# A per-token shift that goes to the score matrix in one SBUF-to-SBUF transfer

## The chip, the cores and the metric

One core of one Trainium2 chip runs the kernel. The metric is the device time of one execution in microseconds (us); lower is better.

## What is computed

One block of cross-attention with its feed-forward part. There are 32 batches of 256 tokens with 256 channels, 77 context rows per batch, 16 heads of 16 channels, and a mask that takes context rows out. Cut to what matters:

```python
xq  = layer_norm(x, qn_w, qn_b);  ctx = layer_norm(context, cn_w, cn_b)
q   = (xq @ q_w).reshape(B, N, H, D)
k,v = split((ctx @ kv_w).reshape(B, M, 2, H, D))
attn = einsum('bnhd,bmhd->bhnm', q, k) * scale
attn = softmax(where(mask, -finfo.max, attn))
x = x + einsum('bhnm,bmhd->bnhd', attn, v) @ proj_w + proj_b
h = layer_norm(x, n2_w, n2_b)
return x + gelu(h @ fc1_w + fc1_b) @ fc2_w + fc2_b
```

## The kernel before

The kernel is written engine by engine, with semaphores; there is no scheduler. Two batches make a pair (512 tokens), 16 pairs in all, and the `body` of each engine does pass j: the attention and the first feed-forward product of pair j, the second feed-forward product of pair j−1, and the preparation of pair j+1. Two passes at each end are written out, the ones between run in a loop. Every product of float32 is three products of a high and a low part; `cT_hi`, `cT_lo`, `xT_hi`, `xT_lo`, `g_hi`, `g_lo` and the like are these parts.

**The shift.** The softmax needs, for each token and head, a value that is subtracted from its scores. TensorE computes masked scores for the maxima (`maxima`, L904, which read QR and KR) and VectorE takes their maximum (`row_max`, L661) into `shift`, one row per token of a group of 128. `shifts` (L669) turns the maxima into what is subtracted, and writes a further column that is 1 for a token with any context row left ("living") and 0 else. TensorE transposes `shift` (`shift_transpose`, L922), ScalarE copies the result out of PSUM (`shift_rows`, L499) into `shiftT`, which lies in the memory of `cT_lo`, and `spread_shift` (L256) brings it into two rows (partitions) of QM: row SHIFT holds 8192 values, 512 tokens for each head, and row ALIVE holds the row of living tokens, repeated for each head. QM is the matrix that `scores` (L926) multiplies with KM; its other rows are the mask and the parts of q.

`spread_shift` has three transfers on SP's queue: 68 rows of 512 bytes from `shiftT` to `sd` in DRAM; then, after a wait for it, 64 of the rows from `sd` to row SHIFT; and the 17th group of four, repeated 16 times, to row ALIVE. In the first pass ScalarE's queue issues them.

**Around it on each engine.** On SP, `spread_shift` is followed by `load_xin` (L278), the load of x for the residual. GpSimd waits for that load in the next pass and adds two rows of biases to the two xin buffers, one after the other (`add_proj_b` L421 and `add_fc2_b` L426). At that time VectorE ends the feed-forward part (`g_high` L721, a cast, and `g_low` L725 of the last groups), splits cT and xT of pair j+1 into parts (L625 and L635, from PSUM), and then does the last `g_low` of pair j, which stands behind these splits, and `k_low` (L642). TensorE transposes cT and xT, does the first two scores, and goes on to `k_proj` (L883) and `q_proj` (L898), which wait for the splits. The parts of k and q go to DRAM and come back as KR and QR for the maxima of the next pair and as KM and QM for its scores.

`o_tok` is the memory of attention's output in token order (`o_tokens`, L675) and of the normalised h (`hn`) after it, until `hT` (L958) has transposed h.

At the start TensorE waits for the first shift's store before eight warming products (`keep_warm`, L1045 to L1047).

Of the kernel before, what the change touches and what calls it, by code (L numbers as in the profile page):

```python
# [9 lines left out]
def xattn_block(nc, x, ctx, maskT, qn_w, qn_b, cn_w, cn_b, n2_w, n2_b, q_w, kv_w, proj_w, proj_b,  # L10
                fc1_w, fc1_b, fc2_w, fc2_b, out):
    F32 = mybir.dt.float32
    F32R = mybir.dt.float32r
    ALU = mybir.AluOpType
    ACT = mybir.ActivationFunctionType
# [5 lines left out]
    H, D = 16, 16  # L21
    P = 128
# [4 lines left out]
    GONE = -float(2 ** 99)  # L27
    NB = 2
    PAIRS = B // NB
    TT = NB * N // P  # L30
    TB = N // P
    KC = C // P
# [5 lines left out]
    SHIFT = M + QROWS  # L38
    ALIVE = SHIFT + 1
    SROWS = ALIVE + 1  # L40
# [9 lines left out]
    with es:  # L50
        def sb(name, shape, dt=F32):
            return es.enter_context(nc.sbuf_tensor(name, shape, dt))

        def sem(name):
            return es.enter_context(nc.semaphore(name))
# [11 lines left out]
        ident = sb("ident", [P, P])  # L67
# [15 lines left out]
        o_tok = sb("o_tok", [P, 2, G * N // 32, 32])  # L83
# [3 lines left out]
        cT_hi, cT_lo = sb("cT_hi", [P, KC, NB * MX], F32R), sb("cT_lo", [P, KC, NB * MX], F32R)  # L87
# [6 lines left out]
        QM = sb("QM", [SROWS, H, TN], F32R)  # L94
        KM = sb("KM", [SROWS, H, NB, MX], F32R)
        KR = sb("KR", [RROWS, H, NB, MX], F32R)
        V = sb("V", [MX, NB, H, E])
        shift = sb("shift", [P, H + 1, TT])
        shiftT = cT_lo[0:(H + 1) * TT].rearrange("p k n -> p (k n)")[:, 0:P]
        QR = sb("QR", [RROWS, RG, TN], F32R)  # L100
        probs = sb("probs", [MX, NSLOT, 4, N])
        o_inv = sb("o_inv", [P, 2, G * N // 32, 1])
# [14 lines left out]

        qd = nc.dram_tensor("qd", [2, H * D, TN], F32, kind="Internal").ap()
        kd = nc.dram_tensor("kd", [2, H * D, NB * MX], F32, kind="Internal").ap()
        sd = nc.dram_tensor("sd", [(H + 1) * TT, P], F32, kind="Internal").ap()  # L120

        ST = [es.enter_context(nc.psum_tensor(f"ST{k}", [P, 512], F32)) for k in range(2)]
        F = [es.enter_context(nc.psum_tensor(f"F{k}", [P, 512], F32)) for k in range(2)]
# [9 lines left out]
        SHT = A[1]  # L133
# [54 lines left out]
        shift_done = sem("shift_done")  # L188
        shiftT_mm = sem("shiftT_mm")
        shiftT_done = sem("shiftT_done")  # L190
        shift_stored = sem("shift_stored")
        shift_loaded = sem("shift_loaded")
        s_mm = sem("s_mm")
        exp_done = sem("exp_done")
# [14 lines left out]
        hT_mm = sem("hT_mm")  # L209
# [45 lines left out]

        def spread_shift(eng, j):  # L256
            eng.wait_ge(shiftT_done, j + 1)
            eng.dma_start(sd, shiftT.bitcast(F32)).then_inc(shift_stored, 16)
            eng.wait_ge(shift_stored, 16 * (j + 1))
            eng.dma_start(QM[SHIFT:ALIVE].bitcast(F32).rearrange("o h (t p) -> o (h t) p", p=P),  # L260
                          sd[0:H * TT].unsqueeze(0)).then_inc(shift_loaded, 16)
            eng.dma_start(QM[ALIVE:SROWS].bitcast(F32).rearrange("o h (t p) -> o h t p", p=P),
                          sd[H * TT:].unsqueeze(0).unsqueeze(0).to_broadcast([1, H, TT, P])).then_inc(shift_loaded, 16)

        block = es.enter_context(nc.Block())

# [1 line left out]
        def _(sp):  # L268
# [78 lines left out]
            def body(j, par, mlp, prep, ahead):  # L347
                if ahead:
                    load_ctx(j + 2)
                    load_xa(j + 2)  # L350
                if prep:
                    store_k(j + 1)
                    store_q(j + 1, 0)
                    gather_k_for_maxima(sp, j + 1)
                    store_q(j + 1, 1)
                    gather_q_for_maxima(j + 1)
                    gather_k_for_scores(sp, j + 1)
                    gather_q_for_scores(j + 1)
                if mlp:
                    store(j - 1, 1 - par, 0)  # L360
                if ahead:
                    load_mask(j + 2)
                if mlp:
                    store(j - 1, 1 - par, 1)
                if prep:
                    spread_shift(sp, j + 1)
                    load_xin(j + 1, 1 - par)
# [94 lines left out]
        def _(act):  # L462
# [35 lines left out]

            def shift_rows(j):  # L499
                act.wait_ge(shiftT_mm, j + 1)  # L500
                act.wait_ge(shift_stored, 16 * j)
                act.activation(shiftT, SHT[0:(H + 1) * TT, 0:P], ACT.Copy).then_inc(shiftT_done, 1)

            def exp(j, p):
                quad = p // 2
# [48 lines left out]
            for n in range(8):  # L554
                mlp_weight_high(n)
            mask_for_scores(0)
            shift_rows(0)
            spread_shift(act, 0)

            def body(j, par, mlp, prep, ahead):  # L560
                for p in range(PB):
                    exp(j, p)
                    if prep and p == 3:
                        k_high(j + 1)
                    if prep and p == 5:
                        q_high(j + 1, 0)
                    if prep and p == 9:
                        q_high(j + 1, 1)
                high_o(j, 0, j + 2 if prep else j + 1)
                if prep:  # L570
                    mask_for_maxima(j + 1)
                high_o(j, 1, j + 2 if prep else j + 1)
                if prep:
                    mask_for_scores(j + 1)
                hT_high(j, 0)
                hT_high(j, 1)

                act.activation(warm[:], eps[:, 0:1], ACT.Gelu)
                act.wait_ge(setup_done, ALL_READY)
                act.wait_ge(setup2_done, 4)  # L580
                gelu(j, 0)
                gelu(j, 1)
                for k in range(2, HC):
                    gelu(j, k)
                    if prep and k == 2:
                        shift_rows(j + 1)
                if prep:
                    act.activation(warm[:], eps[:, 0:1], ACT.Exp)
# [3 lines left out]
        def _(dve):  # L592
            def low(dst, src, hi):
                return dve.tensor_tensor(dst, src, hi.bitcast(F32), ALU.subtract)  # L594
# [29 lines left out]

            def cT_split(j):  # L625
                dve.wait_ge(cT_mm, j + 1)
                dve.wait_ge(shift_stored, 16 * j)
                per_batch = cT_cols.rearrange("p k (b m) -> p (k b) m", m=MX)
                dve.tensor_reduce(per_batch[:, :, M:MX], per_batch[:, :, 0:M], X, ALU.add).then_inc(c_sum_done, 1)
                dve.wait_ge(c_sum_done, j + 1)  # L630
                dve.tensor_copy(cT_hi[:], cT_cols).then_inc(cT_hi_done, 1)
                dve.wait_ge(cT_hi_done, j + 1)
                low(cT_lo[:], cT_cols, cT_hi[:]).then_inc(cT_lo_done, 1)
# [34 lines left out]

            def shifts(j):  # L669
                dve.wait_ge(max_done, RBANKS * (j + 1))  # L670
                dve.tensor_scalar(shift[:, H], shift[:, 0], GONE, None, ALU.is_gt).then_inc(shift_done, 1)
                dve.wait_ge(shift_done, 2 * j + 1)
                dve.tensor_scalar(shift[:, 0:H], shift[:, 0:H], FLOOR, -1.0, ALU.max, ALU.mult).then_inc(shift_done, 1)

            def o_tokens(j, b):  # L675
                dve.wait_ge(o_mix_done, NB * j + b)
                dve.wait_ge(hT_mm, KC * j)
                for qq in range(2):
                    dve.wait_ge(pv_mm, NB * QUADS * j + QUADS * b + 2 * qq + 2)
                    dve.transpose(o_tok[:, qq].rearrange("p n e -> p (n e)"), A[2 * b + qq][:]).then_inc(o_tok_done, 1)  # L680
                dve.wait_ge(o_tok_done, 2 * (NB * j + b + 1))
                dve.reciprocal(o_inv[:], o_tok[:, :, :, D:D + 1]).then_inc(o_inv_done, 1)
# [109 lines left out]
            def body(j, par, mlp, prep, ahead):  # L792
                if prep:
                    cT_split(j + 1)
                    xT_split(j + 1, 1)
                    xT_split(j + 1, 0)
# [64 lines left out]
        def _(pe):  # L861
# [59 lines left out]

            def shift_transpose(j):  # L922
                pe.wait_ge(shift_done, 2 * (j + 1))
                pe.transpose(SHT[0:(H + 1) * TT, 0:P], shift[:].rearrange("p h t -> p (h t)"), ident[:]).then_inc(shiftT_mm, 1)

            def scores(j, p):  # L926
                b, hp = divmod(p, H // 2)
                if p < 2:
                    pe.wait_ge(mask_qk, MASK_PARTS * (j + 1))
                    pe.wait_ge(qm_loaded, QM_LOADS * (j + 1))  # L930
                    pe.wait_ge(shift_loaded, 32 * (j + 1))
                else:
                    pe.wait_ge(exp_done, PB * j + p - 1)
                for i in range(2):
                    h = 2 * hp + i
                    last = pe.matmul(ST[p % 2][0:MX, i * N:(i + 1) * N], KM[:, h, b], QM[:, h, b * N:(b + 1) * N],  # L936
                                     start=True, stop=True)
                last.then_inc(s_mm, 1)
# [68 lines left out]
            def keep_warm(bank, n):  # L1007

                for _ in range(n):
                    pe.matmul(bank[:], kvw_hi[:, 0, 0:P], kvw_hi[:, 0], start=True, stop=True)  # L1010
# [32 lines left out]
                maxima(0, r)  # L1043
            shift_transpose(0)
            pe.wait_ge(setup_done, ALL_READY)  # L1045
            pe.wait_ge(shift_stored, 16)
            keep_warm(F[0], 8)  # L1047

            def body(j, par, mlp, prep, ahead):
# [149 lines left out]
```

## Time and profile before

| | |
|---|---|
| median of 3 runs | 800.75 us (799.76 to 800.93) |
| the profiled execution | 797.48 us, span 795.7 us |
| TensorE matmul busy | 754.7 us (95%) |
| VectorE busy | 625.4 us (79%) |
| ScalarE busy | 562.9 us (71%) |
| GpSimd busy | 181.0 us (23%) |
| transfers | 100.47 MB, mean 126 GB/s |

The span is from the first to the last instruction; the execution's own time has some 2 us more around it. PE is TensorE's matmul, PEld its weight load, DVE VectorE, ACT ScalarE, POOL GpSimd, SP the engine that issues most transfers; a q behind a name (SPq) is the engine's queue of instructions. Matmuls are pipelined and their ends are modelled, so PE reads fuller than it is.

### The profile page before, as it was taken

To read this page: it belongs to the slowest core of one execution; us is meant where nothing else is said; L and a number is where in the kernel's file an instruction comes from. 1 tells how busy PE (TensorE), PEld (TensorE's weight loads), DVE (VectorE), ACT (ScalarE), POOL (GpSimd) and SP (SyncE) were. 2 spreads that over 40 slices of the span, in tenths; PEclk is the share of its full clock that TensorE was granted. 3 is DMA by queue.
4 is the path that set the end of the run, shared out by engine and by line. 5 is a ranking of instruction groups with operands and counts; after the bars stand their busy time and mean duration, and the time that the engine had idled before them with its cause. 6 is when DMAs were issued, how large, how long until landed. Compare 5 with 4: busy or idle time off the path is not lost.

```text
span 795.7 us, 16998 instructions
## 1 busy us (share of the span) xinstructions
PE 754.7 (95%) x5615; PEld 636.0 (80%) x5615; DVE 625.4 (79%) x1379; ACT 562.9 (71%) x781; POOL 181.0 (23%) x185
## 2 busy tenths in 40 slices
PE   6748899999999999999999999999999999999998
PEld 6736779788787979788797978879797888878687
DVE  5737788888888888888888798888888888877453
ACT  4618777777867777786767777776777778676732
POOL 3312032222203222220312222030222222031230
PEclk9769999999999999999999999999999999999999
DMA  8777659394775939486684939667593957639100
GB/s 242 151 113 152 93 154 137 117 146 111 150 120 144 130 122 144 104 162 116 146 120 141 134 109 158 127 134 112 151 147 109 142 120 151 116 106 135 32 28 26
DMA packets 89478, 100.47 MB, mean 126 GB/s; under 512 B 9060, under 2 KB 63576, under 8 KB 89432
## 3 DMA queue, kind: packets, MB, share of 16 engines
q1 hardware_dynamic: 88694, 99.55, 65.0%
q10 hardware_dynamic: 754, 0.53, 0.3%
q8 instruction: 17, 0.28, 0.2%
q14 instruction: 13, 0.11, 0.1%
HBM read 69.22 MB, written 30.83 MB: 126 GB/s over the span
## 4 chain that ended last, share of the span: by engine, by line
PE 54%; DMA 17%; DVE 11%; issue 10%; SPq 4%; ACT 2%; POOL 1%; ACTq 0%; DVEq 0%; POOLq 0%
PE A L866 17%; PE F L866 11%; DMA QR<-qd 7%; PE F L990 4%; PE F L992 4%; PE F L991 4%; PE ST L918 4%; DMA kd<-k_lo 3%; DMA qd<-q_lo 3%; DVE g_lo L594 3%; PE ST L936 3%; PE A L945 3%; DVE xT_hi L638 2%; SPq L247 2%; PE A L961 2%
## 5 line engine op out<-in xcount | busy, mean ns | idle before, releaser
L508 ACT ACTIVATE probs<-ST 78x512 f32<-78x512 f32 x256 | 137.7, 588 | 61.2 <-PE ST L936 57.9
L990 PE MATMUL F<-w_hi,g_hi 128*128 128x256 f32 x480 | 138.5, 289 | 0.0
L594 DVE TENSOR_TENSOR g_lo<-g_f,g_hi 128x512 fp32r<-128x512 f32 x128 | 111.1, 868 | 32.9 <-ACT g_hi L542 30.1
L992 PE MATMUL F<-w_hi,g_lo 128*128 128x256 f32 x480 | 133.9, 279 | 0.0
L991 PE MATMUL F<-w_lo,g_hi 128*128 128x256 f32 x480 | 133.8, 279 | 0.0
L528 ACT ACTIVATE QM<-mask_u 77x2048 fp32r<-77x2048 uint8 x64 | 116.9, 1897 | 0.0
L423 POOL TENSOR_TENSOR xin<-xin,projb 128x1024 f32<-128x1024 f32 x16 | 38.2, 2390 | 317.9 <-DMA xin<-in_x 317.9
L936 PE MATMUL ST<-QM,KM 127*78 127x256 f32 x512 | 93.2, 294 | 5.4 <-ACT probs L508 2.2
L990 PEld LDWEIGHTS F<-w_hi,g_hi 128*128 128x128 f32 x480 | 90.3, 188 | 6.2 <-issue 6.2
L991 PEld LDWEIGHTS F<-w_lo,g_hi 128*128 128x128 f32 x480 | 90.5, 189 | 0.0
L936 PEld LDWEIGHTS ST<-QM,KM 127*78 127x78 f32 x512 | 58.9, 146 | 39.6 <-ACT probs L508 25.9
L992 PEld LDWEIGHTS F<-w_hi,g_lo 128*128 128x128 f32 x480 | 90.1, 188 | 0.0
L434 POOL TENSOR_TENSOR oT_lo<-g_f,oT_hi 128x512 fp32r<-128x512 f32 x32 | 41.3, 1290 | 204.9 <-ACT oT_hi L515 204.9
L666 DVE TENSOR_REDUCE shift<-ST 128x6 f32<-128x462 f32 (+1 forms) x128 | 67.6, 570 | 17.8 <-PE ST L918 16.7
L945 PE MATMUL A<-probs,V 78*32 78x256 f32 x1024 | 68.7, 385 | 0.4 <-ACT probs L508 0.4
L540 ACT ACTIVATE g_f<-F,bias 128x512 f32<-128x512 f32 x64 | 44.2, 690 | 34.1 <-issue 20.2
L533 ACT ACTIVATE xT_hi<-A 128x512 fp32r<-128x512 f32 x32 | 17.4, 596 | 63.8 <-PE A L961 63.8
L680 DVE STREAM_TRANSPOSE o_tok<-A 128x512 f32<-128x512 f32 x64 | 43.3, 694 | 21.2 <-PE A L945 21.2
L540 ACT ACTIVATE g_f<-A,bias 128x512 f32<-128x512 f32 x64 | 44.1, 689 | 20.2 <-PE A L866 14.4
L918 PE MATMUL ST<-KR,QR 125*128 125x234 f32 (+1 forms) x256 | 42.7, 281 | 11.6 <-DMA QR<-qd 6.5
L866 PE MATMUL F<-xT_hi,w_hi 128*128 128x512 f32 x128 | 52.5, 410 | 0.3 <-DVE xT_lo L594 0.3
L866 PE MATMUL A<-xT_hi,w_hi 128*128 128x512 f32 x128 | 52.0, 406 | 0.0
(168 smaller groups left out, 1859.4 us busy)
## 6 DMA issues: line engine op xcount, KB each, us to landing
QM<-qd SPq DMA_DIRECT2D x48, 512.0 KB, 14.4
xa<-in_x SPq DMA_DIRECT2D x16, 512.0 KB, 3.9
qd<-q_hi SPq DMA_DIRECT2D x32, 256.0 KB, 2.3
qd<-q_lo SPq DMA_DIRECT2D x32, 256.0 KB, 2.3
xin<-in_x SPq DMA_DIRECT2D x16, 512.0 KB, 5.2
QR<-qd SPq DMA_DIRECT2D x16, 480.0 KB, 5.2
out<-xin SPq DMA_DIRECT2D x30, 256.0 KB, 7.3
KM<-kd SPq DMA_DIRECT2D x48, 156.0 KB, 6.8
```

Of the source, the lines that this page charges most:

```text
L508: act.activation(probs[:, quad % NSLOT, 2 * (p % 2):2 * (p % 2) + 2], ST[p % 2][0:MX].rearrange("p (h n) -> p h n", n=N), ACT.Exp, scale=S ...
L528: act.activation(QM[0:M, heads], mask_u8[:].rearrange("p b n -> p (b n)").unsqueeze(1).to_broadcast([M, H // MASK_PARTS, TN]), ACT.Copy).t ...
L540: act.activation(g_f[k % 2][:], FC1[k % 4][:], ACT.Gelu, bias=b1).then_inc(gelu_done, 1)
L594: return dve.tensor_tensor(dst, src, hi.bitcast(F32), ALU.subtract)
L666: dve.tensor_reduce(shift[:, 6 * c:6 * c + n, t], max_bank(r)[:, 0:n * MX].rearrange("p (h m) -> p h m", m=MX)[:, :, 0:M], X, ALU.max).the ...
L866: last = pe.matmul(dst, a, b, start=(n == 0), stop=(n == 3 * len(terms) - 1))
L918: last = pe.matmul(max_bank(r)[:, 3 * half * MX:(3 * half + n) * MX].rearrange("p (h m) -> p h m", m=MX), QR[:, 2 * c + half, tok], KR[:, ...
L936: last = pe.matmul(ST[p % 2][0:MX, i * N:(i + 1) * N], KM[:, h, b], QM[:, h, b * N:(b + 1) * N], start=True, stop=True)
L945: last = pe.matmul(A[2 * b + qq][32 * i:32 * (i + 1), g * N:(g + 1) * N], V[:, b, 4 * q + i], probs[:, quad % NSLOT, i], start=True, stop= ...
L990: pe.matmul(dst, g_hi[:, k, tok], w2_hi[:, k], start=(k == 0), stop=False)
L991: pe.matmul(dst, g_hi[:, k, tok], w2_lo[:, k], start=False, stop=False)
L992: last = pe.matmul(dst, g_lo[:, k, tok], w2_hi[:, k], start=False, stop=(k == HC - 1))
```

## The change

The shift is brought from SBUF to SBUF in one transfer of 128 rows of 512 bytes: 64 of them fill row SHIFT and 64 fill row ALIVE. So that there are 64 rows for ALIVE, `shift` has 32 columns per group instead of 17, and VectorE writes the living tokens for all 16 heads from a broadcast of head 0. The copied tile `shiftT` lies in the memory of `o_tok`, not of `cT_lo`, and `sd` and its semaphore are gone. ScalarE's copy then waits for the transpositions of h (long done) and not for the store; VectorE's split of cT loses its wait, and its transposition of o waits for the shift's transfer. At the start the warming products wait for ScalarE's copy and not for the store.

```diff
-        shift = sb("shift", [P, H + 1, TT])
-        shiftT = cT_lo[0:(H + 1) * TT].rearrange("p k n -> p (k n)")[:, 0:P]
+        shift = sb("shift", [P, 2 * H, TT])
+        shiftT = o_tok[:].rearrange("p q n e -> p (q n e)")[:, 0:P]
...
             eng.wait_ge(shiftT_done, j + 1)
-            eng.dma_start(sd, shiftT.bitcast(F32)).then_inc(shift_stored, 16)
-            eng.wait_ge(shift_stored, 16 * (j + 1))
-            eng.dma_start(QM[SHIFT:ALIVE].bitcast(F32).rearrange("o h (t p) -> o (h t) p", p=P),
-                          sd[0:H * TT].unsqueeze(0)).then_inc(shift_loaded, 16)
-            eng.dma_start(QM[ALIVE:SROWS].bitcast(F32).rearrange("o h (t p) -> o h t p", p=P),
-                          sd[H * TT:].unsqueeze(0).unsqueeze(0).to_broadcast([1, H, TT, P])).then_inc(shift_loaded, 16)
+            eng.dma_start(QM[SHIFT:SROWS].bitcast(F32).rearrange("o h (t p) -> o (h t) p", p=P), shiftT).then_inc(shift_loaded, 16)
...
                 act.wait_ge(shiftT_mm, j + 1)
-                act.wait_ge(shift_stored, 16 * j)
-                act.activation(shiftT, SHT[0:(H + 1) * TT, 0:P], ACT.Copy).then_inc(shiftT_done, 1)
+                act.wait_ge(hT_mm, KC * j)
+                act.activation(shiftT, SHT[0:2 * H * TT, 0:P], ACT.Copy).then_inc(shiftT_done, 1)
...
                 dve.wait_ge(cT_mm, j + 1)
-                dve.wait_ge(shift_stored, 16 * j)
...
-                dve.tensor_scalar(shift[:, H], shift[:, 0], GONE, None, ALU.is_gt).then_inc(shift_done, 1)
+                dve.tensor_scalar(shift[:, H:], shift[:, 0:1].to_broadcast([P, H, TT]), GONE, None, ALU.is_gt).then_inc(shift_done, 1)
...
                 dve.wait_ge(hT_mm, KC * j)
+                dve.wait_ge(shift_loaded, 16 * (j + 1))
...
-                pe.transpose(SHT[0:(H + 1) * TT, 0:P], shift[:].rearrange("p h t -> p (h t)"), ident[:]).then_inc(shiftT_mm, 1)
+                pe.transpose(SHT[0:2 * H * TT, 0:P], shift[:].rearrange("p h t -> p (h t)"), ident[:]).then_inc(shiftT_mm, 1)
...
-                    pe.wait_ge(shift_loaded, 32 * (j + 1))
+                    pe.wait_ge(shift_loaded, 16 * (j + 1))
...
             pe.wait_ge(setup_done, ALL_READY)
-            pe.wait_ge(shift_stored, 16)
+            pe.wait_ge(shiftT_done, 1)
             keep_warm(F[0], 8)
```

On SP's queue the shift's piece is followed by the load of xin. Before, at the end of a pass:

```order
L258 DMA sd<-cT_lo 68x128 [waits shiftT_done]
L260 DMA QM<-sd 1x8192 [waits shift_stored]
L262 DMA QM<-sd 1x16x512
L282 DMA xin<-in_x 128x4x256 [waits y_stored]
L288 DMA cn<-in_ctx 77x2x256 [waits cT_mm]
```

And now:

```order
L256 DMA QM<-o_tok 2x64x128 [waits shiftT_done]
L275 DMA xin<-in_x 128x4x256 [waits y_stored]
L281 DMA cn<-in_ctx 77x2x256 [waits cT_mm]
L269 DMA xa<-in_x 128x4x256 [waits xT_mm]
L292 DMA kd<-k_hi 128x2x156 [waits k_lo_done]
```

Two issues and one wait ahead of the load of xin are gone; the issue that is left writes two rows of 64 pieces.

## Rows read from the trace of the kernel before

**Rows 1.** The page, busy us (share of the span) and instructions, TensorE's line.
```profile
PE   754.7 (95%) x5615; PEld 636.0 (80%) x5615; DVE 625.4 (79%) x1379; ACT 562.9 (71%) x781; POOL 181.0 (23%) x185
```

**Rows 2.** TensorE's waits: engine line waited for: total us, times, longest us.
```profile
PE ST L918 <- DMA QR<-qd: 6.5, 10, 1.6
...
PE ST L936 <- DMA QM<-sd: 1.9, 6, 0.5
```

**Rows 3.** Timeline of ScalarE, 366 to 378: start us, us, line, op, out<-in [idle<-releaser].
```profile
369.34 0.27 ACT L502 ACTIVATE cT_lo<-A 68x128 fp32r<-68x128 f32 x1
...
376.03 1.28 ACT L588 ACT_TABLE_LOAD   x1
```

**Rows 4.** Timeline of SP's queue in the same pass: each issue with its duration.
```profile
369.63 0.26 SPq L258 DMA_DIRECT2D sd<-cT_lo  x1
...
371.59 0.56 SPq L262 DMA_DIRECT2D QM<-sd  x1
372.44 0.40 SPq L282 DMA_DIRECT2D xin<-in_x  x1
```

**Rows 5.** Transfers, 370.3 to 371.0, then 372.1 to 372.2: packets, MB, share of 16 engines.
```profile
q1 hardware_dynamic: 72, 0.03, 17.9%
...
q1 hardware_dynamic: 1, 0.03, 210.9%
```

**Rows 6.** The page, transfers: issues, KB each, median us from issue to landing.
```profile
xa<-in_x SPq DMA_DIRECT2D x16, 512.0 KB, 3.9
...
xin<-in_x SPq DMA_DIRECT2D x16, 512.0 KB, 5.2
```

**Rows 7.** Timeline of GpSimd in the same pass.
```profile
377.98 2.39 POOL L423 TENSOR_TENSOR xin<-xin,projb 128x1024 f32<-128x1024 f32 x1 [20.71 <-DMA xin<-in_x]
380.32 2.39 POOL L428 TENSOR_TENSOR xin<-xin,fc2b 128x1024 f32<-128x1024 f32 x1
```

**Rows 8.** Timeline of VectorE in the same pass.
```profile
375.17 0.69 DVE L594 TENSOR_TENSOR g_lo<-g_f,g_hi 128x512 fp32r<-128x512 f32 x1
376.04 0.43 DVE L723 CAST g_hi<-g_f 128x512 fp32r<-128x512 f32 x1 [0.18 <-ACT g_f L540]
376.38 0.48 DVE L629 TENSOR_REDUCE A<-A 128x4 f32<-128x308 f32 x1
...
379.13 0.68 DVE L638 CAST xT_hi<-A 128x512 fp32r<-128x512 f32 x1
379.85 0.69 DVE L594 TENSOR_TENSOR xT_lo<-A,xT_hi 128x512 fp32r<-128x512 f32 x1
380.46 2.80 DVE L594 TENSOR_TENSOR g_lo<-g_f,g_hi 128x512 fp32r<-128x512 f32 x1
```

**Rows 9.** The same two steps where they lie closest, then farthest: ScalarE's copy, GpSimd's add.
```profile
139.46 0.27 ACT L502 ACTIVATE cT_lo<-A 68x128 fp32r<-68x128 f32 x1
...
146.93 2.39 POOL L423 TENSOR_TENSOR xin<-xin,projb 128x1024 f32<-128x1024 f32 x1 [19.36 <-DMA xin<-in_x]
...
598.62 0.27 ACT L502 ACTIVATE cT_lo<-A 68x128 fp32r<-68x128 f32 x1
...
607.41 2.40 POOL L423 TENSOR_TENSOR xin<-xin,projb 128x1024 f32<-128x1024 f32 x1 [20.87 <-DMA xin<-in_x]
```

**Rows 10.** Timeline of TensorE, 374.9 to 384: the first product on xT.
```profile
380.61 0.48 PE L866 MATMUL A<-xT_hi,qw_hi 128*128 128x512 f32 x1
```

**Rows 11.** The chain that ended last, 25 to 70: start us, us, what.
```profile
43.83 8.81 DMA sd<-cT_lo
...
52.77 3.41 PE F L1010 x8
...
57.33 0.26 PE ST L936 x2
```

**Rows 12.** Windows: start:end, us, busy (x) of PE PEld DVE ACT POOL, PEclk, DMA share, GB/s.
```profile
52.70:55.60 2.90, 2.83 (x7) 2.28 (x8) 0.00 (x0) 0.00 (x0) 2.17 (x1) 0.50 0.08 22
55.70:60.00 4.30, 3.82 (x31) 3.17 (x31) 3.37 (x7) 2.16 (x4) 0.00 (x0) 1.00 0.41 121
```

More of the change, by code:

```diff
@@ L119, in xattn_block @@
         kd = nc.dram_tensor("kd", [2, H * D, NB * MX], F32, kind="Internal").ap()
-        sd = nc.dram_tensor("sd", [(H + 1) * TT, P], F32, kind="Internal").ap()
         ST = [es.enter_context(nc.psum_tensor(f"ST{k}", [P, 512], F32)) for k in range(2)]
@@ L190, in xattn_block @@
         shiftT_done = sem("shiftT_done")
-        shift_stored = sem("shift_stored")
         shift_loaded = sem("shift_loaded")
```

## The prediction

> **What bounds the kernel now.** I read the page's busy shares first: TensorE is busy 754.7 us of the span [rows 1], so whatever does not reach its queue costs nothing. Then the waits of TensorE, to see what this change can touch: it waits 1.9 us in all for the shift's transfer (six times, 0.5 us at most) and 6.5 us for QR, which the maxima read [rows 2]. So the removed round trip through DRAM is worth little at the place where it is waited for. Third, the timeline of one pass, engine by engine, since the transfer stands ahead of another one in SP's queue. I count from the end of ScalarE's copy of the shift, 369.61 us (369.34 + 0.27) [rows 3], and call it zero.
>
> In that pass SP issues the store at 0.02, the two loads end at 2.54, and the load of xin is issued at 2.83 [rows 4]. The store's 72 packets lie between 0.7 and 1.4 and take 17.9% of 16 engines over 0.7 us, so 2.0 us of one engine, 29 ns for a row of 512 bytes; the 32 KB of the first load are a single packet that begins between 2.49 and 2.59 and holds one engine for 3.4 us (210.9% of 16 engines over 0.1 us) [rows 5]. The load of xin has its piece on that engine too: it takes 5.2 us where the equally large load of xa takes 3.9 [rows 6]. GpSimd adds to xin as soon as it has landed, at 8.37, and adds twice, 2.39 us each [rows 7]. Now VectorE: its last g_lo of the pass asks at 10.85, takes 2.80 us where the others take 0.69, and ends 0.55 after the second add ends (13.65 against 13.10) [rows 7, 8]. The timelines of all fourteen such passes show it held in this way, and only this one: the operations between, which read PSUM, run beside the adds at 0.68 to 0.69 [rows 8]. So VectorE's operation on two SBUF tensors and GpSimd's add exclude each other, and whoever is first goes first. What is ahead of the adds today is the pair of g_lo at 5.56 and the cast of g_hi at 6.43, which ends at 6.86 [rows 8]. The adds begin between 7.20 and 8.52 after the copy over the fourteen passes, first and last of them in [rows 9]. They miss the cast by 0.34 us at the least.
>
> **What the change does to each step.**
>
> *The wait of the scores.* One hop in place of two brings the shift 1 to 2 us earlier, more than any wait for it. Its gain has an upper bound of 1.9 us [rows 2] and a lower one of nothing: ScalarE reloads its table until 377.31 in the pass shown [rows 3], and the exponentials of the early scores can't start before. I take −0.8.
>
> *The load of xin.* The new transfer has three dimensions as the second load has, so I give its issue 0.56 us [rows 4]; the xin load is then issued at about 0.7, 2.1 earlier. It lands when its slowest engine is done, and that is one that carried the shift. The shift's first packet comes 0.7 after the store's issue today [rows 5], and 0.3 later with the longer issue, so at 1.1 instead of 2.54, 1.45 earlier. How long two rows of 32 KB in 128 pieces take no row shows. Fast end: 64 pieces on each of two engines at 29 ns, 1.9 us. Slow end: 3.4 us, as the row takes today [rows 5]. Today 64 KB go to the same two partitions as well, so I take a value near the slow end, 3.2 us. The adds then begin about 1.45 to 1.65 earlier: at 5.6 to 7.0 instead of 7.2 to 8.5 [rows 9]. The cast asks at 6.43. Six of the fourteen adds begin before 7.88 today and nine before 8.13, so that six to nine would come ahead of it. I take seven.
>
> *A pass in which they collide.* The add holds from about 6.3 to 8.7. The cast ends some 0.3 later (as g_lo does 0.55 after, and the cast is 0.26 shorter [rows 8]), at 9.0 instead of 6.86. VectorE's splits of cT and xT follow without a gap and shift by the same 2.1: xT's end at 10.93 becomes 13.0, and the first product on it, which TensorE starts at 11.0 [rows 8, 10], waits 2.0. 
>
> The Trainium skill, SBUF — State Buffer, section "Who interferes with whom", says that casts in a two-port mode and operations with two SBUF inputs contend with GpSimd for one pair of ports, by an exclusive lock for the whole instruction. The trace agrees for two inputs (2.80 us against 0.69) and has no such case for the cast. By the rule the sum stands as below; if the trace's one kind were all, the collisions would cost nothing and the sum would be that of the first rival.
>
> *A pass in which they don't.* The adds end 1.45 earlier, g_lo is held that much less, and K's store and QR's load follow earlier. The bound is the 6.5 us of waits for QR over the passes [rows 2]. I take −0.35 a pass.
>
> *The start.* The first store waits 8.81 us behind the loads of QM; eight warming products come after it and take 3.41 us; the scores follow at 57.33 [rows 11]. Without the second hop the scores could begin 1.5 to 2.5 us earlier. But the warming products now wait for the copy, so they run nine microseconds before and TensorE then stands idle again. Today they run at a granted clock of 0.50 (1.2 GHz), and what follows runs at 1.00 (2.4 GHz) [rows 12]. If the first products run at the low level, they cost about as much as the hop saves. I take +0.3, bounds −2.5 and +5.
>
> *The rest.* The row of living tokens has 64 columns instead of 4: the next operation, of 64 columns, takes 26 ns longer than today's with 4, so 16 times 26 ns, 0.4 us. The wider weight load of the transposition is hidden under the product ahead. ScalarE's copy has the same columns. VectorE's new wait for the shift before o's transposition is met by then, since the attention that it reads comes after the scores. I take +0.4, bounds 0 and 1.5.
>
> Sum: −0.8 + 7 × 1.5 − 7 × 0.35 + 0.3 + 0.4 = +8.0 us. The profiled execution took 797.48 us, so it would take 805.5; the median of the runs is 800.75, and against it I forecast **808.5 us**.
>
> **The rivals.**
>
> *The add comes behind the cast in every pass.* The two engines need 3.4 us or more, or the cast isn't held. For it: the slow end is what a row shows, and no row shows a cast that is held. Against: even at the slow end six adds come out ahead of the cast. Price: −0.8 − 14 × 0.35 + 0.7 = −5.0, 795.7 us. This is the side opposite to the forecast.
>
> *The add comes ahead of the cast in every pass.* Two engines share what one does today, and the transfer takes 2.4 to 2.9 us; the adds begin 2 to 2.4 earlier, between 4.9 and 6.5. Price: 14 × 1.5 − 0.8 + 0.7 = +20.9, 821.7 us. The Trainium skill, SBUF — State Buffer, section "Door 1: the DMA port swizzle", gives one port's partitions about 27 GB/s, by which 64 KB take an estimated 2.4 us; the trace's row runs at 9.7 GB/s, with other loads beside it.
>
> *The add comes ahead of the last g_lo before it as well.* At the fast end, 1.9 us, the adds begin 2.95 earlier, between 4.3 and 5.6, ahead of g_lo at 5.56. The first add then holds g_lo and the second the cast, some 4 us in place of 2.1, 3.5 us a pass: 14 × 3.5 − 0.1 = +48.9, 849.7 us.
>
> *The shift is no earlier.* If rows of 512 bytes into one partition are so slow that the engines end where they do today, nothing moves: 800 to 802 us.
>
> **How the numbers follow.** Some passes collide and some don't: 0.40, and its own range is 801 to 817. None: 0.30. All: 0.14. Two operations held: 0.08. No earlier: 0.08. A measurement of this kernel can tell about 0.2%, 1.6 us, from no change. Faster is the rival with none and a little of the forecast's low end, 0.33; the same is the last rival and some more of that end, 0.11; slower is the rest, 0.56. The range leaves out the 849.7 and the outer parts of its neighbours: 794 to 825.
>
> **What would show it.** In the changed profile: one issue of QM<-o_tok of about 0.56 us and xin's load 0.7 us after the copy; GpSimd's first add at 5.6 to 7.0; the cast of g_hi with a maximum of about 2.5 us in place of 0.43 in the passes that collide, TensorE's product on xT waiting 2 us there, and the last g_lo at 0.69; in the other passes g_lo at about 1.4 to 2. No wait of the scores for the transfer after the first pass. I am wrong if the casts stay at 0.43 everywhere, or if the adds begin where they do today; wrong in size if TensorE recovers the wait later in the pass.

## The result, and the profile after

The changed kernel takes 812.79 us (median of 4 runs, 809.89 to 815.21) against 800.84 us of the kernel before (the three runs shown above and one of 805.30). The ratio is 1.0135, with a 95% interval of 1.0095 to 1.0175: slower, as forecast, and by 12.0 us where 8.0 were forecast. Medians and ranges here count every execution, ratios leave out those that took over 1.5% more than the fastest of their kernel. The profiled execution is the slowest of the four, 815.21 us with a span of 813.2; the profiled execution before, 797.48 us, is faster than all four of its kernel and has a span of 795.7. The 17.5 us between the two spans are what the rows below divide up.

First the page's busy times and TensorE's waits after (engine, line, what was waited for: total us, times, longest us).

```profile
PE 766.8 (94%) x5615; PEld 644.1 (79%) x5615; DVE 625.0 (77%) x1379; ACT 562.2 (69%) x781; POOL 183.7 (23%) x185
```
```profile
PE A L859 <- DVE cT_lo L587: 9.5, 9, 1.2
PE ST L929 <- DMA QM<-o_tok: 7.1, 1, 7.1
...
PE A L859 <- DVE xT_lo L587: 4.9, 8, 0.6
...
PE ST L911 <- DMA QR<-qd: 1.7, 3, 0.7
```

Against [rows 1, 2]: the scores wait for the shift only once, at the start, and the wait for QR has fallen from 6.5 to 1.7 us. In their place stand two waits that were hardly there: nine times for cT_lo and eight times for xT_lo, 14.4 us.

One of the nine passes, after its copy, which ends at 378.58 us; SP's queue, GpSimd, VectorE and TensorE in this order.

```profile
378.61 0.62 SPq L256 DMA_DIRECT2D QM<-o_tok  x1
379.53 0.39 SPq L275 DMA_DIRECT2D xin<-in_x  x1
```
```profile
384.80 2.38 POOL L416 TENSOR_TENSOR xin<-xin,projb 128x1024 f32<-128x1024 f32 x1 [18.55 <-DMA xin<-in_x]
387.13 2.55 POOL L421 TENSOR_TENSOR xin<-xin,fc2b 128x1024 f32<-128x1024 f32 x1
```
```profile
383.61 0.43 DVE L716 CAST g_hi<-g_f 128x512 fp32r<-128x512 f32 x1
...
385.02 2.44 DVE L716 CAST g_hi<-g_f 128x512 fp32r<-128x512 f32 x1 [0.18 <-ACT g_f L533]
387.38 0.47 DVE L621 TENSOR_REDUCE A<-A 128x4 f32<-128x308 f32 x1
...
391.45 0.68 DVE L587 TENSOR_TENSOR g_lo<-g_f,g_hi 128x512 fp32r<-128x512 f32 x1
```
```profile
388.94 0.34 PE L859 MATMUL A<-cT_hi,kvw_hi 128*128 128x156 f32 x1 [0.96 <-DVE cT_lo L587]
391.59 0.50 PE L859 MATMUL A<-xT_hi,qw_hi 128*128 128x512 f32 x1 [0.61 <-DVE xT_lo L587]
```

The first add begins at 6.2 us after the copy instead of 8.37 in [rows 7]. It is 0.22 us ahead of the last cast, and the cast takes 2.44 us instead of 0.43 [rows 8]: it ends when the add has ended. All that VectorE does next is late by two microseconds, and TensorE waits for it at its first product on cT and again at its first on xT. The second add overlaps the end of the cast and takes 2.55 us instead of 2.39. The last g_lo, which took 2.80 us, now takes 0.68. The cast just before, at 383.61, has no add beside it and takes 0.43.

And a pass that isn't held, whose copy ends at 471.66: GpSimd's add, then VectorE's cast and last g_lo.

```profile
478.20 2.56 POOL L416 TENSOR_TENSOR xin<-xin,projb 128x1024 f32<-128x1024 f32 x1 [18.89 <-DMA xin<-in_x]
```
```profile
478.08 0.43 DVE L716 CAST g_hi<-g_f 128x512 fp32r<-128x512 f32 x1 [0.18 <-ACT g_f L533]
...
482.50 1.17 DVE L587 TENSOR_TENSOR g_lo<-g_f,g_hi 128x512 fp32r<-128x512 f32 x1
```

Here the add is 0.12 us behind the cast, and it is the add that is stretched, to 2.56 us. So 0.3 us decide between a pass of 45.5 us and one of 47.5.

Where the 17.5 us lie is read from ScalarE's copies, one a pass: first the line in the kernel before, then after (duration min/median/max, first and last start). The second copy begins at 94.22 before and at 95.97 after.

```profile
L502 ACT ACTIVATE cT_lo<-A x16: 266/266/273, 43.5 to 736.3; 68x128 fp32r<-68x128 f32 x16
```
```profile
L495 ACT ACTIVATE o_tok<-A x16: 276/277/278, 43.5 to 753.8; 128x128 f32<-128x128 f32 x16
```

To the second copy 1.75 us are lost, between the second and the last (fourteen passes) 15.8, and after that nothing. Pass by pass, each against the same pass of before, the nine held ones lose 16.7 us, 1.86 each, and the five others gain 0.9.

The start, in windows (start:end, us, busy (x) of PE PEld DVE ACT POOL, PEclk, DMA share, GB/s):

```profile
43.90:47.90 4.00, 3.93 (x12) 3.08 (x13) 1.01 (x4) 0.00 (x0) 0.00 (x0) 0.50 1.09 130
48.00:51.30 3.30, 1.03 (x10) 0.79 (x8) 3.01 (x6) 0.00 (x0) 0.00 (x0) 1.00 1.11 202
51.40:55.90 4.50, 0.00 (x0) 0.00 (x0) 0.92 (x2) 0.00 (x0) 2.34 (x1) 0.50 0.68 146
56.10:64.90 8.80, 8.48 (x34) 6.81 (x38) 0.66 (x2) 4.02 (x9) 0.00 (x0) 0.50 0.14 42
65.10:70.00 4.90, 4.83 (x50) 3.01 (x42) 3.42 (x15) 3.21 (x7) 0.00 (x0) 1.00 0.46 143
```

The warming products run from 44 us, and a few transpositions behind them end at 49.0. TensorE then has nothing to do until the shift lands at 56.0, and its first scores and projections run at a granted clock of 0.50, the lower level of 1.2 GHz, until 65.0. Before, the clock stood at 1.00 from 55.7 on [rows 12].

### The profile page after: what moved, and what is told of

Read it like the earlier page. It is cut to its first block, busy times and chain, and to the rows that moved or that the text cites. A ratio compares the mean times of both kernels' runs of the same rounds, so it can differ in the third digit from the quotient of the medians.

```text
span 813.2 us, 16964 instructions
## 1 busy us (share of the span) xinstructions
PE 766.8 (94%) x5615; PEld 644.1 (79%) x5615; DVE 625.0 (77%) x1379; ACT 562.2 (69%) x781; POOL 183.7 (23%) x185
## 4 chain that ended last, share of the span: by engine, by line
PE 78%; DVE 8%; DMA 6%; issue 4%; ACT 2%; SPq 1%; ACTq 0%; POOL 0%; DVEq 0%; POOLq 0%
PE A L859 24%; PE F L859 14%; PE A L938 7%; PE ST L929 6%; PE F L983 6%; PE F L984 6%; PE F L985 6%; PE ST L911 3%; DMA QR<-qd 2%; PE A L954 2%; PE A L911 2%; DVE g_hi L716 2%; DVE xT_hi L630 2%; DMA QM<-o_tok 1%; DMA qd<-q_lo 1%
## 5 line engine op out<-in xcount | busy, mean ns | idle before, releaser
L587 DVE TENSOR_TENSOR g_lo<-g_f,g_hi 128x512 fp32r<-128x512 f32 x128 | 92.4, 722 | 33.0 <-ACT g_hi L535 30.2
L929 PE MATMUL ST<-QM,KM 127*78 127x256 f32 x512 | 96.7, 301 | 11.0 <-DMA QM<-o_tok 7.1
L929 PEld LDWEIGHTS ST<-QM,KM 127*78 127x78 f32 x512 | 60.7, 151 | 46.0 <-ACT probs L501 30.0
L658 DVE TENSOR_REDUCE shift<-ST 128x6 f32<-128x462 f32 (+1 forms) x128 | 67.7, 570 | 17.1 <-PE ST L911 15.8
L533 ACT ACTIVATE g_f<-A,bias 128x512 f32<-128x512 f32 x64 | 44.1, 690 | 20.1 <-PE A L859 14.4
L859 PE MATMUL A<-xT_hi,w_hi 128*128 128x512 f32 x128 | 51.8, 405 | 0.0
L587 DVE TENSOR_TENSOR xT_lo<-A,xT_hi 128x512 fp32r<-128x512 f32 x64 | 42.8, 689 | 11.6 <-ACT xT_hi L526 10.5
```

Of the source, the lines that this page charges most:

```text
L533: act.activation(g_f[k % 2][:], FC1[k % 4][:], ACT.Gelu, bias=b1).then_inc(gelu_done, 1)
L658: dve.tensor_reduce(shift[:, 6 * c:6 * c + n, t], max_bank(r)[:, 0:n * MX].rearrange("p (h m) -> p h m", m=MX)[:, :, 0:M], X, ALU.max).the ...
L859: last = pe.matmul(dst, a, b, start=(n == 0), stop=(n == 3 * len(terms) - 1))
```

## The experiments

The theory: whichever of GpSimd's add and VectorE's cast comes first holds the other, and the change puts the add first in some passes. The main rival: the passes are longer because of the new transfer itself. Each ratio is to executions of the kernel before that were taken beside the run; their medians are 801.85 to 802.10 us. "The loop" is the stretch from ScalarE's second copy to its last, 642.0 us before and 657.9 in the changed kernel.

**1. The adds behind the cast.** GpSimd's first add also waits for the last cast of g_hi.

```diff
             def add_proj_b(j, par):
                 pool.wait_ge(xin_loaded, 16 * (j + 1))
+                if not (isinstance(j, int) and j == 0):
+                    pool.wait_ge(g_hi_done, HC * j)
```

> The changed kernel, in which GpSimd's first add of a pass also waits until VectorE has done the last cast of g_hi. Nothing of the transfers is altered. Theory (an add that begins first holds the cast): the casts stay at 0.43 us in all fourteen passes, the first add begins at about 6.9 us after the copy instead of 6.2 to 6.6, the last g_lo takes about 1.5 us, and every pass takes what the five undisturbed ones of the changed kernel took (45.3 to 46.0 us). Nine passes at some 2.1 us less: the profiled 815 becomes about 796, a ratio to the kernel before of about 0.995, at most 1.003. Rival (the passes are longer because of the transfer itself, two rows of QM filled on two engines beside the load of xin): the transfer is the same, the passes stay at 47.5 to 48.2 us and the time at about 812, ratio 1.015.

Measured: 796.77 us (794.70 to 798.48), ratio 0.9925 (0.9896 to 0.9954). All 32 casts of the run take 0.43 us (duration min/median/max):

```profile
L718 DVE CAST g_hi<-g_f x32: 426/427/429, 102.0 to 786.6; 128x512 fp32r<-128x512 f32 x32
```

In the changed kernel the same row is

```profile
L716 DVE CAST g_hi<-g_f x32: 426/428/2633, 101.3 to 805.1; 128x512 fp32r<-128x512 f32 x32
```

The transfers are the same in both, and the shift's packets lie at the same place (from 1.3 to 3.7 or 4.1 us after the copy), so they are not what costs; the rival falls. The loop takes 638.6 us: its whole loss hangs on the order of two instructions, and without it the kernel is faster than the one before.

**2. The adds behind the last g_lo.** The same edit with `g_lo_done`.

> As the run before, but GpSimd waits for the last g_lo of the pass instead, so that no operation of VectorE on two SBUF tensors meets an add there. Theory: casts at 0.43 us and the last g_lo at 0.69 us in all passes; TensorE's waits for cT_lo and xT_lo (14.4 us) are gone and those for QR stay near the 1.7 us of the changed kernel or below. The adds begin at about 11.6 after the copy and end at 16.4, and the next reader of their result on VectorE comes at 28, so nothing waits for them. About 794 to 796, ratio 0.990 to 0.997; at most 2 us better than the run before. Rival (the transfer itself): 812 as before. A second way out: the adds, put later, hold another operation of VectorE, which would show as a longer row there.

Measured: 795.21 us (794.00 to 796.83), ratio 0.9902 (0.9869 to 0.9935). The add now waits for g_lo, and TensorE's wait for QR is down to one:

```profile
381.70 2.39 POOL L418 TENSOR_TENSOR xin<-xin,projb 128x1024 f32<-128x1024 f32 x1 [23.95 <-DVE g_lo L589]
```
```profile
PE ST L913 <- DMA QR<-qd: 0.9, 1, 0.9
```

The last g_lo takes 0.68 us in every pass, and a pass 45.3 to 45.7 us. Nothing later on VectorE is held.

**3. The adds earlier still.** SP issues the load of xin ahead of the shift's transfer.

```diff
                 if prep:
-                    spread_shift(sp, j + 1)
                     load_xin(j + 1, 1 - par)
+                    spread_shift(sp, j + 1)
```

> The changed kernel with the load of xin ahead of the shift's transfer in SP's order. It then waits only for the store of y, issued 8.2 us before the copy's end and about 6.8 us under way, so it is issued some 2.3 us earlier and doesn't share engines with the shift; the adds begin at about 3 us after the copy. Theory (whoever is first holds the other): the first add meets the g_lo at 4.3, the second the cast of g_hi behind it; the last cast ends 2.5 to 3.5 us late in every pass, 14 times, less what the undisturbed last g_lo gives back: 835 to 850 us, ratio 1.04 to 1.06. Rival (the transfer's company with the load of xin is what costs): the shift's transfer runs beside less, and the time falls to 800 or below.

Measured: 859.92 us (855.90 to 865.12), ratio 1.070 (1.0652 to 1.0747). GpSimd, then VectorE, in the pass whose copy ends at 395.29, the clock behind it, and the normalisation of xa over the run:

```profile
397.29 2.78 POOL L416 TENSOR_TENSOR xin<-xin,projb 128x1024 f32<-128x1024 f32 x1 [14.34 <-DMA xin<-in_x]
400.03 2.83 POOL L421 TENSOR_TENSOR xin<-xin,fc2b 128x1024 f32<-128x1024 f32 x1
```
```profile
398.14 5.27 DVE L587 TENSOR_TENSOR g_lo<-g_f,g_hi 128x512 fp32r<-128x512 f32 x2 [0.33 <-ACT g_hi L535]
```
```profile
406.70:413.30 6.60, 6.58 (x28) 5.55 (x31) 3.45 (x7) 2.81 (x6) 0.00 (x0) 0.50 0.14 43
```

```profile
L615 DVE TENSOR_SCALAR xa<-xa,moms,rstd x64: 400/408/2541, 10.5 to 745.9; 128x256 f32<-128x256 f32 x64
```

Two g_lo take 5.27 us instead of 1.4. The last cast comes at 9.2 instead of 6.4. The direction is the theory's, though both adds met a g_lo here and neither the cast. So it is in seven passes; in the other seven the first add held the normalisation of xa (L615, with one tensor as its input), 2.50 to 2.54 us instead of 0.41. The size is more than expected. The four passes at full clock take 48.8 to 49.1 us, some 3.5 more than one that isn't held, as the expectation had it; in ten others TensorE's clock falls to 0.50 behind the longer idle times, with up to 51.4 us for a pass, and behind the last copy, where it is 0.50 for 13.7 us, 7.5 more are lost. The expectation had counted neither.

**4. A multiplication for the cast.** VectorE writes the same g_hi by a product with 1.0.

```diff
-                dve.tensor_copy(g_hi[:, k], g_f[k % 2][:]).then_inc(g_hi_done, 1)
+                dve.tensor_scalar(g_hi[:, k], g_f[k % 2][:], 1.0, None, ALU.mult).then_inc(g_hi_done, 1)
```

> The changed kernel, in which VectorE writes g_hi's last two groups by a multiplication with the constant 1.0 in place of the cast. Theory (what an add excludes is an operation that moves two elements at a time, whatever its name): if the multiplication takes the cast's 0.43 us it is held as the cast is, some 2.4 to 2.6 us in the passes in which the add is ahead of it, and the time stays at 810 to 815, ratio 1.01 to 1.02; if it takes clearly longer (0.55 us or more, one element at a time) it runs beside the add, no pass is held, and the time falls to about 796 to 799 plus 14 times the longer operation. Rival (only the cast is excluded): 0.43 us and not held, about 796.

Measured: 811.63 us (806.79 to 822.30), ratio 1.0146 (1.0091 to 1.0202).

```profile
L716 DVE TENSOR_SCALAR g_hi<-g_f x32: 426/427/2605, 103.7 to 796.9; 128x512 fp32r<-128x512 f32 x32
```

It takes the cast's 0.43 us, and it is held as the cast is, up to 2.6 us, in four of the fourteen passes of this profile. So the cast is nothing special. That it is the mode of moving two elements at a time is consistent with this and not shown: the slower form, which the theory expected to run beside the add, didn't come about.

**5. The changed kernel once more,** unaltered.

> The changed kernel once more, unaltered. Theory (a pass is held when the first add begins before the cast asks, at 6.42 us after the copy, and the begin varies from pass to pass): another count of held passes than nine of fourteen, each with an add that begins before 6.42, none with one that begins after it; the profiled time is about 797.5 plus 2 us for each held pass, within 3 us; the median lies at 810 to 816.

Measured: 816.97 us (808.85 to 824.39), ratio 1.021 (1.0148 to 1.0273); the profiled execution took 808.85. Six passes are held this time. In the two profiles of the changed kernel every pass whose add begins at 6.40 us after the copy or earlier is held (15 of 15), and none whose add begins at 6.41 or later (13). The price comes out the same twice: gate_ghi with no held pass took 796.66 us in its profile, so six cost 2.03 each and nine (815.21) 2.06 each. The median is a little above the 810 to 816 that were expected. The number of held passes differs from run to run, and so the time does.

**6. The start.** The warming products wait for the loads of QM.

```diff
-            pe.wait_ge(shiftT_done, 1)
+            pe.wait_ge(qm_loaded, QM_LOADS)
             keep_warm(F[0], 8)
```

> The changed kernel, in which the eight warming products at the start wait for the loads of QM and KM (last one landed at about 50.5 us) and not for ScalarE's copy (43.8 us). Theory (the first pass is longer because its first products run at a granted clock of 0.50): the warming products run from about 50.7 to 54, the shift lands at or before 56 since the next pair's loads come later, the granted clock is 1.00 when the scores begin at about 55 to 57, and the first pass takes some 49 to 50.5 us instead of 52.4. 2 to 3.6 us less than the changed kernel, about 809 to 811; the passes after it still collide. Rival (the clock is not what costs; the shift's own 12 us are): the first pass stays within 0.7 us of 52.4.

Measured: 817.25 us (811.73 to 821.18), ratio 1.017 (1.0127 to 1.0213); ten passes held in its profile. The clock was 1.00 at the first scores, as the theory said, and the first pass was no shorter, 52.2 us:

```profile
54.80:60.00 5.20, 4.73 (x35) 4.01 (x33) 4.05 (x8) 3.61 (x8) 0.00 (x0) 1.00 0.43 133
70.00:82.00 12.00, 9.47 (x60) 7.63 (x56) 10.30 (x27) 10.44 (x6) 5.94 (x8) 1.00 1.10 146
82.10:88.80 6.70, 5.84 (x26) 5.75 (x27) 3.04 (x6) 2.68 (x4) 0.00 (x0) 0.50 1.05 124
```

It fell again from 82.0 to 88.9 us, behind a wait of 1.7 us for the last maxima that all versions up to here have. So the first pass came out as the rival had it; because of this fall the run alone does not decide, and the next one does.

**7. Adds and start together,** edits 2 and 6.

> gate_glo and warm_qm together: GpSimd waits for the last g_lo, and the warming products at the start wait for the loads of QM. warm_qm had the granted clock at 1.00 when the scores began, but it fell to 0.50 from 82.0 to 88.9 us behind TensorE's wait of 1.7 us for the last maxima, and its first pass took 52.2 us, no better than 52.4. Theory (the fall takes back what the warm start gave): the same here, a first pass of 51.5 to 53 us against gate_glo's 53.1, and 794 to 795.5 us. Rival (the fall was by chance): a first pass of about 50 and 792 us.

Measured: 793.28 us (791.83 to 797.82), ratio 0.9893 (0.985 to 0.9936). The clock stays at 1.00 from 55.4 us to the end, and the first pass takes 49.3 us: the rival held, the fall of run 6 does not come every time. First a window of this run, then two of gate_glo:

```profile
55.50:93.70 38.20, 32.82 (x242) 24.94 (x241) 29.51 (x71) 27.68 (x37) 6.20 (x9) 1.00 0.74 129
```
```profile
56.10:62.90 6.80, 6.49 (x27) 5.80 (x28) 0.66 (x2) 3.78 (x8) 0.00 (x0) 0.50 0.02 6
...
86.90:90.20 3.30, 3.30 (x17) 3.30 (x16) 1.38 (x2) 2.68 (x4) 0.00 (x0) 0.50 1.07 130
```

Runs 6 and 7 start alike and differ in the fall, 52.2 against 49.3 us for the first pass. With the clock up throughout, it is 3.7 us shorter than gate_glo's 53.1. The times of the two whole runs overlap, so a gain of the whole is not shown by this pair.

**8. The same with eight more warming products** at the wait of 1.7 us.

```diff
+                if not mlp:
+                    keep_warm(F[0], 8)
                 if prep:
                     pe.wait_ge(max_done, RBANKS * (j + 1) + 8)
```

> As gate_warm, with eight more warming products in the first pass where TensorE waits 1.7 us for the last maxima. Theory (in the first pass the clock is what costs): no fall behind that wait, a granted clock of 1.00 from about 55 us to the end, a first pass of 49 to 50 us, and 790.5 to 792.5 us; the ratio to the kernel before about 0.986. Rival: the products only lengthen the pass, 795 us or more.

Measured: 790.93 us (790.25 to 792.50), ratio 0.9858 (0.9821 to 0.9896), the best version here. Its granted clock over the first pass, and over the loop:

```profile
53.80:92.00 38.20, 34.48 (x246) 26.36 (x245) 29.79 (x72) 27.96 (x38) 5.93 (x8) 1.00 0.74 129
```
```profile
64.00:787.00 723.00, 714.28 (x5387) 602.02 (x5383) 563.47 (x1275) 533.34 (x744) 165.34 (x155) 1.00 0.65 122
```

The first pass takes 49.6 us, as in gate_warm. So the further products are not shown to gain anything: the intervals overlap, and between the two profiles 2.3 us lie ahead of the first copy (44.73 against 42.41), where the first loads come in.

**9. The kernel before with the adds behind g_lo.** The edit of run 2 in the kernel before.

> The kernel before, whose GpSimd waits with its first add for the last g_lo of the pass, as the run gate_glo did with the changed kernel. Theory (the adds' place is worth what gate_glo showed, and the shift's own transfer little): the last g_lo takes 0.69 us in place of 1.7 to 2.8, K's store and QR's load follow earlier, TensorE's 6.5 us of waits for QR fall to about 1 and a pass takes 45.5 us in place of 45.9; TensorE's waits for the shift (1.9 us) stay. About 4 to 5 us less than the kernel before: 796 to 798, ratio 0.993 to 0.997. Then the new transfer in itself is worth what is left between this run and gate_glo, at most 3 us. Rival (the gain of gate_glo comes from the transfer): the time stays at that of the kernel before, ratio 0.998 or above.

Measured: 795.48 us (792.05 to 796.29), ratio 0.9902 (0.9866 to 0.9937), the same as gate_glo and a little better than the 796 to 798 expected. Its waits:

```profile
PE ST L938 <- DMA QM<-sd: 2.3, 6, 0.6
...
PE ST L920 <- DMA QR<-qd: 1.6, 1, 1.6
```

The loop takes 636.9 us, and 637.1 in gate_glo. So the 2.3 us of waits for the shift are gone in gate_glo, and its time in the loop is not less. What ends last there instead stands in the chain of waits of gate_glo (start us, us, what):

```profile
376.51 0.71 ACT L583
...
377.80 0.20 ACT warm L583
378.00 0.49 ACT probs L503
378.49 0.04 issue
378.54 0.46 PE ST L931 x2
```

ScalarE reloads its table, and the exponentials and the next scores follow; the shift is not in the chain of this pass.

**10. The kernel before with the adds and the filler,** to compare the two ways of the shift at their best.

> The kernel before, with GpSimd's adds behind the last g_lo as in before_gate, and the eight further warming products in the first pass as in gate_warm_fill. It differs from gate_warm_fill in the shift's way alone (through DRAM, and the warming products at the start wait for its store). Theory (the new transfer is worth nothing in the loop, and about 1.4 us at the start, where before_gate and the kernel before took 50.7 to 51.8 us for the first pass and gate_warm 49.3): passes of 45.4 to 45.7 us, a first pass of 50.5 to 52 us, 792 to 794 us against 790.9. Rival (it is worth something in every pass too): 796 or more.

Measured: 793.24 us (792.31 to 795.84), ratio 0.9881 (0.9845 to 0.9917). The loop takes 637.1 us here and 637.2 in gate_warm_fill; the first pass 51.6 against 49.6. So the new transfer is worth nothing in a pass. At the start these two profiles differ by some 2 us, the new transfer and the place of the warming products together; before, both hops were waited for there. The two ratios' intervals overlap.

## Why the prediction was right, point by point

The forecast was 808.5 us, +8.0 over its base (800.75 + 8.0 is 808.75); the medians differ by 12.0 and the profiled spans by 17.5. The mechanism was the forecast's, and it is shown by runs 1 to 3 and 5. Between the profiles the losses came out larger than taken and the gains smaller: 16.7 us for the held passes instead of 10.5, −0.9 for the others instead of −2.45, nothing for the scores' wait instead of −0.8, and 1.75 at the start instead of 0.3. The terms:

- **The load of xin.** Predicted: issue of 0.56 us, xin's load at 0.7, the shift's packets from 1.1, 3.2 us for them, the adds 1.45 to 1.65 earlier. Measured: issue 0.62, load at 0.66 to 0.95, packets from 1.28, 2.4 to 2.8 us for the 128 packets in the fourteen passes, the adds at 6.38 on average instead of 7.96, 1.58 earlier. The forecast of the adds came out because two readings were off together: the transfer is shorter than taken, but so is the 32 KB packet of before, which takes 3.4 us in the pass that was read and 2.35 to 3.48 over the fourteen, 2.95 on average, so there was less to gain. The second rival had the transfer's 2.4 to 2.9 us right and was wrong in what follows: it put the adds 2 to 2.4 earlier. The Trainium skill, SBUF — State Buffer, section "Door 1: the DMA port swizzle", gives one port's partitions some 27 GB/s. The trace agrees: the 64 KB in 2.4 to 2.8 us are 27 down to 23 GB/s, so the estimate of 2.4 us by that figure is the measured lower end.
- **How many passes.** Seven were taken; nine and six were found. The count of "six to nine" went a step too far: adds 1.65 earlier bring ahead of the cast those before 8.08, and these are seven; the ninth lies before 8.13. The adds were expected to spread over 1.4 us, about as before. They lie within 0.43 us (6.17 to 6.60) and by chance just around the cast, so that the count came out near seven was luck.
- **Whether the cast is held.** No row showed it; taken as held, and it is, 2.40 to 2.63 us where 2.5 was said. This is also what the Trainium skill says of casts in a two-port mode on the same page, in the section "Who interferes with whom", and it counts products with a constant among them: run 4 agrees, 2605 against 427 ns. This case of the rule is thus decided by the trace.
- **The price of a held pass.** 1.5 us was mis-sized: 1.86 against the same pass before, 2.0 to 2.1 against a pass that isn't held. The step that failed is the place of the wait and what TensorE gets back. I let it wait 2.0 us at xT, and get 0.5 back at QR; it waits earlier, some 1.06 us at the product on cT (9.5 us in nine times), and 0.6 more at xT (4.9 in eight). These two make 1.6 of the 1.86. And its clock falls behind two of the nine, below, which no term had.
- **A pass that isn't held.** −0.35 was taken, −0.18 measured. With the adds out of the way altogether (run 9) it is −0.37 a pass: 642.0 to 636.9 us over fourteen.
- **The wait of the scores.** −0.8 was taken between −1.9 and 0, and 0 is right by run 9. The reason given for the lower end, ScalarE's table [rows 3], is what stands in the chain of the one pass shown there.
- **The start.** +0.3 was mis-sized; it is +1.75 between the two profiles. The first pass varies: 50.7 and 51.8 us in two profiles with the start of before, 52.2 to 54.7 in six with the changed one. The clock at 0.50 until 65.0, which was named, is one cause: with it up, as in run 7, the pass takes 49.3, less than before. A second part was not foreseen, and no run separates the two: with the warming products earlier, the transpositions of the next pair, and with them its loads, come earlier too, at 48.18 us, and the shift's packets lie among them, 4.2 us long instead of 2.4 to 2.8.
- **The rest.** As said: the operation for the living tokens takes 195 ns instead of 170, sixteen times, 0.4 us.

The rival of two held operations was priced at 849.7 us; with two operations held in each pass, in run 3, it costs 859.9.

## What to carry to other kernels

A transfer that becomes shorter also moves what stands behind it in its queue, and the worth of the change can lie wholly there: here the transfer itself gave nothing in the loop, and the load behind it, 1.6 us earlier, cost 2 us in each of six to nine passes. Where an engine off the critical path shares something with one on it, its work should wait for the moment that is harmless and not start as soon as its data is there: one wait on GpSimd was worth 1% in the kernel before and 2% in the changed one. When a forecast turns on an order of two instructions that lie 0.3 us apart, put the wait in and measure the version that doesn't depend on it.

## What the runs showed of the hardware that I had not expected

TensorE's clock falls in the middle of the kernel behind a held cast. In the changed kernel it is 0.50 in two stretches behind held passes, and the two passes take 48.1 and 48.2 us where six of the other seven take 47.5 to 47.7 (the seventh, 48.2 without a fall, has a further wait of 0.6 us for QR). Windows around the first:

```profile
618.00:621.30 3.30, 2.19 (x15) 1.48 (x14) 3.20 (x6) 2.12 (x5) 3.30 (x2) 1.00 0.61 181
621.40:624.70 3.30, 3.30 (x15) 2.99 (x15) 2.90 (x6) 1.63 (x4) 0.00 (x0) 0.50 0.00 0
624.80:628.00 3.20, 3.20 (x29) 2.03 (x28) 1.58 (x4) 1.60 (x3) 0.00 (x0) 1.00 0.56 181
```

TensorE was busy 2.19 of 3.30 us ahead of it, with one wait of 1.01 us for cT_lo, and the products that follow run at 1.2 GHz. Other held passes, with the same wait, show no fall. In the four profiles with held passes (the changed kernel twice, runs 4 and 6) the clock falls in 8 of 29 held passes and in none of the 27 others. So a held cast costs its waits, and now and then 0.5 to 1.1 us more; what decides that stays open here.
